# Where GpSimd multiplies the first twelve heads' probabilities, in a fused cross-attention and feed-forward kernel

## The chip, the cores and the metric

One Trainium2 chip, one core. The time is device time in microseconds (us) of one execution of the whole program. TensorE (PE) does matmuls and transposes, ScalarE (ACT) activations and copies, VectorE (DVE) and GpSimd (POOL) elementwise work and reductions, SyncE (SP) issues the DMAs. Each engine works through its own list in order, and waits on semaphores.

## The reference

64 batches of 128 tokens by 128 features, each with a context of 77 keys by 96 features, 16 heads of 64:

```python
q, k, v = layernorm(x) @ Wq, ctx @ Wk, ctx @ Wv            # split into heads
x = x + softmax(q k^T / 8) v @ Wo + bo
# feed-forward: activations rounded per token to 127 steps, weights ternary
h = silu(bitlinear(layernorm(x), w_gate)) * bitlinear(layernorm(x), w_up)
x = x + bitlinear(h, w_down)
```

`bitlinear` scales each row by 127 over its largest magnitude, rounds it, and multiplies by weights rounded to -1, 0, 1.

## The kernel before

The weights of a head are folded once: scores are `x^T G` with G = (Wq Wk^T) ctx^T, made per head for a group of four batches at once (128 x 308, four times 77 keys), and the values are `V' = ctx (Wv Wo)`, kept in `vp_dram` and loaded again per batch (`vp`). Products that need full float32 are split into a lead (`g_hi`, fp32r) and a rest (`g_lo` = full minus lead), three matmuls each.

The program is one software pipeline of 68 steps, `for i in range(BATCHES + LAG)`. In step i these stages run side by side, each engine's order being the order in which its `step` function calls them:
- batch i: scores (PE, L1092 to L1096), row maximum (DVE, L793), shift into `prob` (DVE, L800), exponential (ACT, L555), row sums (DVE, L804) and reciprocals `rowrcp` (DVE, L809), and the multiplication of `prob` by them (POOL, L429). Heads 0 to 11 and 12 to 15 are handled apart: 924 and 308 elements per partition.
- batch i-1: transposes of `prob` (PE, L1050, which wait for both multiplications, `p_ready`), copies (ACT, L518), the product with `vp` (PE, L1068, into score bank 0), residual (DVE `add_y`, L822).
- batch i-2: second layernorm and rounding to `x2r` (DVE L746 to L776, POOL L436/439), its transpose (PE, L1106), gate and up products (PE, L1133, L1144), tanh (ACT, L587).
- batch i-3: gate times up (DVE L715, L721), maximum, `h_round` (DVE, L742: `hr = hh * hscale + ROUND`, 128 x 512 float32, SBUF to SBUF), `whole_h` (ACT, L581).
- batch i-4: transposes of `hw`, down product (PE, L1118), `add_down` (DVE, L833), after which the next scores may be written.
- the next group: four of its sixteen heads' G per step (PE `make_next_g`, L936 to L938; ACT `copy_next_g`, L502 lead and L526 `g_full`; POOL `split_next_g`, L422), until step 59. ACT makes the fourth copy after the second exponential. Two or three chunks of V per step (PE L1004 to L1006, ACT L534, SP store).

The layernorm statistics of coming batches (DVE L659, L663) are taken in the second and third of each four steps. The k of a step is its place among four, i % 4.

The end of a step's list on VectorE is: `x2_round`, sums of twelve heads, `add_y`, reciprocal of twelve (L809), `add_down` (waits for the down product), sums of four, `h_round` (L742), reciprocal of four (L809). GpSimd's whole list is in `step` at L462 to L481.

A rest of G is waited for by ScalarE's copy of the same buffer two heads on (L525), and, in the first step of a group, by the third matmul of the scores (L1095).

Of the kernel before, what the change touches and what calls it, by code (L numbers as in the profile page):

```python
# [77 lines left out]
def runs(b):  # L78
    return 0 <= b < BATCHES


def next_group(i):
    return i < BATCHES - GROUP
# [17 lines left out]
def steps(step):  # L101
    for i in range(BATCHES + LAG):
        step(i, i % TURN, i // GROUP, i // TURN)


def build(nc, x_d, xt_d, ctx_d, wq_d, wk_d, wv_d, wo_d, bo_d, wf_d, vp_d, out_d):
    with ExitStack() as stack:
# [264 lines left out]
        @block.gpsimd  # L372
        def _(pool):
            pool.memset(ident[:, :], 0.0).then_inc(consts, 1)
            pool.memset(mean_ones[:, :], 1.0 / (DIM * HIDDEN)).then_inc(consts, 1)
            pool.memset(minus_half[:, :], -0.5).then_inc(consts, 1)
            pool.memset(eps[:, :], EPS).then_inc(consts, 1)
            pool.wait_ge(consts, 4)
            pool.affine_select(out=ident[:, :], in_=ident[:, :], compare_op=ALU.not_equal, fill=1.0,
                               base=0, pattern=[[-1, 128]], channel_multiplier=1).then_inc(ident_ready, 1)  # L380
            pool.wait_ge(ident_ready, 1)
            pool.tensor_copy(ident_bf[:, :], ident[:, :]).then_inc(ident_ready, 1)

            def norm_rstd(g, p):
                pool.wait_ge(mv1_done, g * GROUP + GROUP)
                pool.tensor_tensor(rstd1[:, p, :], mv1[:, p, :, 1], eps[:, :], ALU.add).then_inc(var1_done, 1)
                pool.wait_ge(var1_done, g + 1)
                pool.tensor_tensor(rstd1[:, p, :], rstd1[:, p, :], minus_half[:, :], ALU.pow)\
                    .then_inc(rstd1_done, 1)

            def xt_rest(g, p):
                pool.wait_ge(xt_hi_done, g + 1)
                pool.tensor_tensor(xt_lo[:, p, :, :], xt_in[:, :, :], xt_hi[:, p, :, :].bitcast(F32),
                                   ALU.subtract).then_inc(xt_split, 1)

            def add_bias(p):
                pool.tensor_tensor(xb[:, p, :, :], x_in[:, p, :, :],
                                   bo[:, :].unsqueeze(1).broadcast_to([128, GROUP, DIM]), ALU.add)\
                    .then_inc(xb_done, 1)

            def ctx_lo_part(g, p):
                cols = slice(p * GCOLS, (p + 1) * GCOLS)
                pool.wait_ge(ctx_hi_done, g + 1)
                pool.tensor_tensor(ctx_lo[:, cols], ctx_in[:, p, :], ctx_hi[:, cols].bitcast(F32), ALU.subtract)\
                    .then_inc(ctx_split, 1)

            ctx_lo_part(0, 0)
            norm_rstd(0, 0)
            xt_rest(0, 0)
            ctx_lo_part(1, 1)  # L410
            pool.wait_ge(bo_loaded, 16)
            add_bias(0)

            def step(i, j, g, turn):
                k, p = j % GROUP, (j // GROUP) % 2

                def split_next_g(n):
                    if next_group(i):
                        pool.wait_ge(g_copied, i * GH + n + 1)
                        h = k * GH + n  # L420
                        lo, hi = (t[:, 1 - p, :, h * KEYS:(h + 1) * KEYS] for t in (g_lo, g_hi))
                        pool.tensor_tensor(lo, g_full[:, n % 2, :].rearrange("p (b k) -> p b k", b=GROUP),  # L422
                                           hi.bitcast(F32), ALU.subtract).then_inc(g_split, 1)

                def probabilities(n, h0, h1):
                    if runs(i):
                        pool.wait_ge(rcp_done, i * 2 + n + 1)
                        part = prob[:, j % 2, h0:h1, :]
                        pool.tensor_tensor(part, part, rowrcp[:, j % 2, h0:h1].unsqueeze(2)  # L429
                                           .broadcast_to([128, h1 - h0, KEYS]), ALU.mult).then_inc(p_ready, 1)  # L430

                def second_rstd():
                    b, r = i - 2, j % 2
                    if runs(b):
                        pool.wait_ge(mv2_done, b + 1)
                        pool.tensor_tensor(rstd2[:, r:r + 1], mv2[:, r, 1:2], eps[:, 0:1], ALU.add)\  # L436
                            .then_inc(var2_done, 1)
                        pool.wait_ge(var2_done, b + 1)
                        pool.tensor_tensor(rstd2[:, r:r + 1], rstd2[:, r:r + 1], minus_half[:, 0:1], ALU.pow)\
                            .then_inc(rstd2_done, 1)  # L440

                def second_scales():
                    b, r = i - 2, j % 2
                    if runs(b):
                        pool.wait_ge(xstep_done, b + 1)
                        if i >= 4:
                            pool.wait_ge(up_used, b - 1)
                        pool.tensor_tensor(fdeq[:, r, :], wdeq[:, 0:2], xstep[:, r:r + 1].broadcast_to([128, 2]),
                                           ALU.mult).then_inc(fdeq_done, 1)
                        pool.wait_ge(fdeq_done, b + 1)  # L450
                        pool.tensor_tensor(hdeq[:, r:r + 1], fdeq[:, r, 0:1], fdeq[:, r, 1:2], ALU.mult)\
                            .then_inc(hdeq_done, 1)

                def hidden_scale():
                    b, q = i - 3, (j + 1) % 2
                    if runs(b):
                        pool.wait_ge(hstep_done, b + 1)
                        if i >= 5:
                            pool.wait_ge(down_added, b - 1)
                        pool.tensor_tensor(ddeq[:, q:q + 1], wdeq[:, 2:3], hstep[:, q:q + 1], ALU.mult)\  # L460
                            .then_inc(ddeq_done, 1)
                split_next_g(0)  # L462
                second_rstd()
                split_next_g(1)
                if next_group(i):
                    if k == 0:
                        norm_rstd(g + 1, 1 - p)
                    elif k == 2:
                        xt_rest(g + 1, 1 - p)
                        if next_group(i + GROUP):  # L470
                            ctx_lo_part(g + 2, p)
                    elif k == 3:
                        if i >= GROUP:
                            pool.wait_ge(y_added, i - 3)
                        add_bias(1 - p)
                split_next_g(2)
                hidden_scale()
                second_scales()
                split_next_g(3)
                probabilities(0, 0, 12)  # L480
                probabilities(1, 12, HEADS)  # L481

            steps(step)

        @block.scalar
# [746 lines left out]
```

## Time and profile before

| | |
|---|---|
| median of 3 runs | 684.49 us (684.01 to 685.23) |
| profiled execution | 681.06 us, span 679.5 us |
| mean granted TensorE clock | 0.986 |

| engine | busy us | share of the span | instructions |
|---|---|---|---|
| PE | 636.8 | 94% | 4538 |
| DVE | 609.7 | 90% | 1637 |
| ACT | 567.2 | 83% | 1274 |
| POOL | 495.4 | 73% | 778 |

Busy time counts an instruction from its start to its end, also when it stands still inside. Matmuls overlap, and their ends are modelled.

### The profile page before, as it was taken

The page shows a single profiled execution, that of the slowest core. Times are in us where ns is not written, and L with a number is a line of the kernel's source. Part 1 is how long each engine was busy: PE and PEld are TensorE (multiplying, and loading weights), DVE is VectorE, ACT ScalarE, POOL GpSimd, SP SyncE. Part 2 cuts the span into 40 slices and gives each one's busy share as a digit, 9 for nine tenths or more (in the row PEclk, how much of TensorE's full clock was granted, in tenths as well). Part 3 has the DMA queues.
Part 4 walks back from the last instruction along what each step waited for, and adds up shares of the span by engine and source line. Part 5 has one row for each costly group of instructions (what it writes and reads, how often), then busy time and mean ns, then how long its engine had stood idle before and what let it go on. Part 6 is the DMA issues. An engine that isn't in the chain of part 4 may idle for free.

```text
span 679.5 us, 15066 instructions
## 1 busy us (share of the span) xinstructions
PE 636.8 (94%) x4538; PEld 557.8 (82%) x4538; DVE 609.7 (90%) x1637; ACT 567.2 (83%) x1274; POOL 495.4 (73%) x778
## 2 busy tenths in 40 slices
PE   8799999999999999999999999999999999999763
PEld 7578889888888888888888888888888888887551
DVE  5948999999999999999999999999999999999995
ACT  5668889989888898989889898988989898887543
POOL 1557888797878878787977878787778878876340
PEclk9989999999999999999999999999999999999996
DMA  6455556455365645546564553656455464545210
GB/s 219 125 151 152 172 146 176 137 160 156 106 181 158 191 125 154 156 111 183 147 189 136 151 158 106 175 149 188 134 156 162 117 180 123 167 137 147 70 54 16
DMA packets 172303, 98.88 MB, mean 146 GB/s; under 512 B 5824, under 2 KB 165440, under 8 KB 172224
## 3 DMA queue, kind: packets, MB, share of 16 engines
q1 hardware_dynamic: 172224, 97.93, 50.5%
q8 instruction: 38, 0.62, 0.4%
q14 instruction: 41, 0.34, 0.2%
HBM read 53.34 MB, written 44.56 MB: 144 GB/s over the span
## 4 chain that ended last, share of the span: by engine, by line
PE 39%; ACT 17%; DVE 16%; POOL 14%; issue 11%; DMA 1%; SPq 0%; DVEq 0%; ACTq 0%
PE score_ps L1068 11%; POOL prob L429 10%; PE free_ps L1050 7%; POOL g_lo L422 4%; ACT prob L555 4%; ACT g_hi L502 3%; PE v_ps L1004 3%; ACT g_full L526 3%; PE v_ps L1006 2%; PE v_ps L1005 2%; ACT prob_t L518 2%; ACT vst L534 2%; DVE hbuf L721 2%; DVE hmax L726 2%; PE score_ps L1092 2%
## 5 line engine op out<-in xcount | busy, mean ns | idle before, releaser
L422 POOL TENSOR_TENSOR g_lo<-g_full,g_hi 128x308 fp32r<-128x308 f32 x240 | 196.3, 818 | 117.1 <-ACT g_full L526 117.1
L429 POOL TENSOR_TENSOR prob<-prob,rowrcp 128x924 f32<-128x924 f32 (+1 forms) x128 | 158.3, 1254 | 7.7 <-DVE rowrcp L809 7.7
L1068 PE MATMUL score_ps<-vp,prob_t 128*128 128x128 f32 (+1 forms) x1280 | 153.7, 275 | 4.2 <-DVE prob L800 4.2
L1068 PEld LDWEIGHTS score_ps<-vp,prob_t 128*128 128x128 f32 (+1 forms) x1280 | 147.9, 192 | 4.9 <-DVE prob L800 4.9
L518 ACT ACTIVATE prob_t<-free_ps 128x512 f32<-128x512 f32 (+1 forms) x192 | 95.8, 531 | 33.2 <-PE free_ps L1050 32.7
L804 DVE TENSOR_REDUCE rowsum<-prob 128x12 f32<-128x924 f32 (+1 forms) x128 | 100.7, 786 | 8.3 <-ACT prob L555 8.0
L793 DVE TENSOR_REDUCE rowmax<-score_ps 128x12 f32<-128x924 f32 (+1 forms) x128 | 101.0, 789 | 7.6 <-PE score_ps L1096 7.6
L555 ACT ACTIVATE prob<-prob,rstd 128x924 f32<-128x924 f32 (+1 forms) x128 | 103.1, 806 | 4.0 <-DVE prob L800 4.0
L1050 PE MATMUL free_ps<-ident,prob 128*128 128x128 f32 (+1 forms) x640 | 93.0, 275 | 12.9 <-POOL prob L429 12.7
L800 DVE TENSOR_TENSOR prob<-score_ps,rowmax 128x924 f32<-128x924 f32 (+1 forms) x128 | 101.0, 789 | 0.1
L534 ACT ACTIVATE vst<-v_ps 122x512 f32<-122x512 f32 (+1 forms) x158 | 95.3, 603 | 5.8 <-PE v_ps L1006 5.8
L1050 PEld LDWEIGHTS free_ps<-ident,prob 128*128 128x128 f32 (+1 forms) x640 | 68.9, 138 | 22.2 <-issue 13.9
L502 ACT ACTIVATE g_hi<-free_ps 128x308 fp32r<-128x308 f32 x120 | 50.8, 423 | 26.2 <-PE free_ps L938 26.1
L1004 PE MATMUL v_ps<-wp_hi,ctx_hi 96*122 96x512 f32 (+1 forms) x158 | 68.5, 433 | 3.6 <-ACT vst L534 3.6
L1092 PE MATMUL score_ps<-g_hi,xt_hi 128*128 128x462 f32 (+1 forms) x192 | 68.5, 357 | 0.7 <-DVE out_sb L833 0.7
L1093 PE MATMUL score_ps<-g_hi,xt_lo 128*128 128x462 f32 (+1 forms) x192 | 67.5, 352 | 0.0
L1096 PE MATMUL score_ps<-g_lo,xt_hi 128*128 128x462 f32 (+1 forms) x192 | 67.4, 351 | 0.0
L1006 PE MATMUL v_ps<-wp_hi,ctx_lo 96*122 96x512 f32 (+1 forms) x158 | 62.8, 398 | 0.0
L1005 PE MATMUL v_ps<-wp_lo,ctx_hi 96*122 96x512 f32 (+1 forms) x158 | 62.8, 397 | 0.0
L502 ACT ACTIVATE g_hi<-g_ps 128x308 fp32r<-128x308 f32 x124 | 53.2, 429 | 4.8 <-PE g_ps L938 4.8
L526 ACT ACTIVATE g_full<-g_ps 128x308 f32<-128x308 f32 x120 | 52.3, 436 | 0.0
L936 PE MATMUL g_ps<-ctx_hi,at_hi 96*128 96x308 f32 x124 | 49.0, 395 | 2.0 <-DVE g_lo L685 2.0
(119 smaller groups left out, 1534.5 us busy)
## 6 DMA issues: line engine op xcount, KB each, us to landing
vp<-vp_dram SPq DMA_DIRECT2D x64, 576.0 KB, 4.5
vp_dram<-vst SPq DMA_DIRECT2D x64, 308.0 KB
vp_dram<-vst SPq DMA_DIRECT2D x32, 256.0 KB
vp_dram<-vst SPq DMA_DIRECT2D x32, 180.0 KB
xt_in<-xt_dram SPq DMA_DIRECT2D x16, 256.0 KB, 4.4
x_in<-x_dram SPq DMA_DIRECT2D x16, 256.0 KB, 4.7
vp_dram<-vst SPq DMA_DIRECT2D x32, 128.0 KB
out_dram<-out_sb SPq DMA_DIRECT2D x16, 256.0 KB, 4.6
```

Of the source, the lines that this page charges most:

```text
L422: pool.tensor_tensor(lo, g_full[:, n % 2, :].rearrange("p (b k) -> p b k", b=GROUP), hi.bitcast(F32), ALU.subtract).then_inc(g_split, 1)
L429: pool.tensor_tensor(part, part, rowrcp[:, j % 2, h0:h1].unsqueeze(2) .broadcast_to([128, h1 - h0, KEYS]), ALU.mult).then_inc(p_ready, 1)
L502: act.activation(g_hi[:, p, :, h * KEYS:(h + 1) * KEYS], bank_[:, 0:GCOLS] .rearrange("p (b k) -> p b k", b=GROUP), ACT.Copy).then_inc(g_h ...
L518: act.activation(prob_t[:, c0:c1, :], PT_BANK[n][:, 0:(c1 - c0) * TOKENS] .rearrange("p (c t) -> p c t", t=TOKENS), ACT.Copy).then_inc(pt_ ...
L534: act.activation(vst[0:rows, n // 2, n % 2 * 512:(n % 2 + 1) * 512], SETUP[v_bank(tv * V_FILLS + f)][0:rows, :], ACT.Copy).then_inc(v_copi ...
L555: act.activation(part, part, ACT.Exp, scale=rstd1[:, p, k:k + 1]).then_inc(exp_done, 1)
L793: dve.tensor_reduce(out=mx, in_=ps, axis=AX.X, op=ALU.max).then_inc(max_done, 1)
L800: dve.tensor_tensor(pr, ps, mx_b, ALU.subtract).then_inc(s_shifted, 1)
L804: dve.tensor_reduce(out=rowsum[:, q, h0:h1], in_=prob[:, q, h0:h1, :], axis=AX.X, op=ALU.add).then_inc(sum_done, 1)
L1004: pe.matmul(out, hi, whi, start=True, stop=False)
L1050: last = pe.transpose(PT_BANK[n][0:P_ROWS[c], (c - c0) * TOKENS:(c - c0 + 1) * TOKENS], prob[:, 1 - q, :, :].rearrange("p h k -> p (h k)") ...
L1068: last = pe.matmul(y_ps, prob_t[0:P_ROWS[c], c, :], vp[0:P_ROWS[c], s, c, :], start=(c == 0), stop=(c == P_CHUNKS - 1))
```

## The change

In GpSimd's list, `probabilities(0, 0, 12)`, the multiplication of the first twelve heads (128 x 924), moves from behind `split_next_g(3)` to ahead of it. The one of the last four heads stays behind it. Nothing else changes: the same instructions with the same waits.

```diff
                 hidden_scale()
                 second_scales()
+                probabilities(0, 0, 12)
                 split_next_g(3)
-                probabilities(0, 0, 12)
                 probabilities(1, 12, HEADS)
```

## Rows read from the trace of the kernel before

**Rows 1.** Stretch: us, busy us (count) of PE, PEld, DVE, ACT, POOL; clock, DMA.
```profile
311.39:350.69 39.30, 38.57 (x280) 34.15 (x280) 36.43 (x101) 35.13 (x82) 31.67 (x49) 1.00 0.54 153
625.50:655.06 29.56, 21.71 (x152) 16.76 (x150) 29.35 (x71) 15.49 (x28) 11.24 (x21) 1.00 0.29 82
75.40:586.80 511.40, 501.35 (x3617) 443.56 (x3616) 474.01 (x1302) 456.38 (x1042) 411.36 (x637) 1.00 0.54 152
586.80:625.50 38.70, 37.54 (x273) 32.56 (x272) 35.53 (x94) 33.21 (x74) 27.44 (x43) 1.00 0.50 140
```

**Rows 2.** Waits in total: us, times, longest us.
```profile
POOL g_lo L422 <- ACT g_full L526: 117.1, 80, 5.4
...
DVE out_sb L833 <- PE score_ps L1118: 28.7, 45, 2.7
...
PE free_ps L1050 <- POOL prob L429: 12.7, 33, 2.9
```

**Rows 3.** Chain that ended last, a part: start us, us, what.
```profile
313.55 2.36 POOL prob L429 x2
316.05 1.06 PE free_ps L1050 x8
```

**Rows 4.** DVE, steps 28 to 31: start us, us, instruction, [idle before].
```profile
311.39 0.22 DVE L809 RECIPROCAL rowrcp<-rowsum 128x12 f32<-128x12 f32 x1
...
312.43 0.48 DVE L742 TENSOR_SCALAR hbuf<-hbuf,hscale 128x512 f32<-128x512 f32 x1
...
321.08 0.22 DVE L809 RECIPROCAL rowrcp<-rowsum 128x12 f32<-128x12 f32 x1
...
322.70 0.48 DVE L742 TENSOR_SCALAR hbuf<-hbuf,hscale 128x512 f32<-128x512 f32 x1
...
323.63 0.69 DVE L715 SCALAR_TENSOR_TENSOR hbuf<-hbuf,free_ps 128x512 f32<-128x512 f32 x1 [0.18 <-ACT hbuf L587]
...
331.63 0.22 DVE L809 RECIPROCAL rowrcp<-rowsum 128x12 f32<-128x12 f32 x1
...
332.34 0.48 DVE L742 TENSOR_SCALAR hbuf<-hbuf,hscale 128x512 f32<-128x512 f32 x1
...
339.60 1.12 DVE L804 TENSOR_REDUCE rowsum<-prob 128x12 f32<-128x924 f32 x1 [0.38 <-ACT prob L555]
...
340.83 0.22 DVE L809 RECIPROCAL rowrcp<-rowsum 128x12 f32<-128x12 f32 x1
...
342.60 0.48 DVE L742 TENSOR_SCALAR hbuf<-hbuf,hscale 128x512 f32<-128x512 f32 x1
```

**Rows 5.** POOL, rests ahead of the multiplications in steps 29 and 30, and a pair.
```profile
322.09 0.79 POOL L422 TENSOR_TENSOR g_lo<-g_full,g_hi 128x308 fp32r<-128x308 f32 x1 [2.22 <-ACT g_full L526]
322.83 2.59 POOL L429 TENSOR_TENSOR prob<-prob,rowrcp 128x924 f32<-128x924 f32 x2
...
332.40 1.07 POOL L422 TENSOR_TENSOR g_lo<-g_full,g_hi 128x308 fp32r<-128x308 f32 x1 [1.35 <-ACT g_full L526]
```

**Rows 6.** DVE and POOL in step 62, where no G is split.
```profile
645.20 0.22 DVE L809 RECIPROCAL rowrcp<-rowsum 128x12 f32<-128x12 f32 x1
...
645.91 1.60 DVE L742 TENSOR_SCALAR hbuf<-hbuf,hscale 128x512 f32<-128x512 f32 x1
...
645.49 1.74 POOL L429 TENSOR_TENSOR prob<-prob,rowrcp 128x924 f32<-128x924 f32 x1 [1.47 <-DVE rowrcp L809]
```

**Rows 7.** All engines: reciprocal of step 27, last rest matmul of step 28.
```profile
301.55 0.22 DVE L809 RECIPROCAL rowrcp<-rowsum 128x12 f32<-128x12 f32 x1
...
304.85 0.30 PE L1096 MATMUL score_ps<-g_lo,xt_hi 128*128 128x308 f32 x1
```

**Rows 8.** One line, DVE: ns min/median/max, first and last start.
```profile
L742 DVE TENSOR_SCALAR hbuf<-hbuf,hscale x64: 474/478/1603, 66.7 to 673.3; 128x512 f32<-128x512 f32 x64
```

## The prediction

> **What bounds the kernel now.** I read the page first, then the stretches: TensorE is busy nearly everywhere, at the full granted clock (1.00, 2.4 GHz), through the steady part [rows 1]. So I looked for the little it waits, and for the engine behind it. The list of waits has three entries that concern the change [rows 2]: GpSimd sits 117.1 us waiting for ScalarE's copy `g_full`, most of it ahead of a fourth rest of G; TensorE waits 12.7 us, 33 times, for GpSimd's probabilities ahead of the transposes (L1050); VectorE waits 28.7 us for TensorE's down product (L833). The chain of waits then shows the link that the change attacks: two multiplications of probabilities from 313.55, and the transposes at 316.05 right behind them [rows 3].
>
> The steady state repeats every four steps: steps 28 to 31 take 39.30 us from one L809 of twelve heads to its fourth successor, with TensorE busy 38.57 and VectorE 36.43 [rows 1, 4]. So TensorE has 0.7 us to win per four steps, and VectorE is only 2.9 us from being the bound itself. The next question is what an earlier multiplication does to VectorE.
>
> **What the change does, step by step.** GpSimd's first multiplication (924 elements) needs only the reciprocal L809 of the first twelve heads. Call the start of that reciprocal s.
>
> 1. Start. Before, GpSimd stood in front of the fourth rest until ScalarE's copy came: 2.22 us idle ahead of 322.09, while the reciprocal had started at 321.08 [rows 4, 5]. Now it starts as in the last four steps, where there is no G to split: reciprocal 645.20, multiplication 645.49, so s + 0.29; it takes 1.74 and ends at s + 2.03 [rows 6]. GpSimd is free by then: it was idle from 319.87 (s was 321.08) and, with 1.35 us ahead of 332.40, from 331.05 (s was 331.63) [rows 5].
>
> 2. The fourth rest moves behind it. It starts when the multiplication is over, near s + 2.0, and takes 0.79; the second multiplication (a pair is 2.36, the big one 1.74 of it, so some 0.65 [rows 3, 6]) ends near s + 3.7 even with 0.25 lost in between. Before, it ended at 322.83 + 2.59 = 325.42, s + 4.34 [rows 4, 5]. So TensorE's wait for the probabilities goes: at most 12.7 us; by count 28 of the 33 waits can lie in the even steps 4 to 58, 10.8 us. Who waits for the rest of G: ScalarE's second `g_full` of the next step and, once in four steps, the third score matmul. That matmul (L1096) of step 28 started at 304.85, where s of step 27 was 301.55 [rows 7], so at s + 3.30; the rest will be there near s + 2.03 + 0.25 + 0.79 = s + 3.07, before it was 1.80 in step 29. I price this at 0: 0.23 us are left over. Upper bound 0.2 us per four steps, should the signal take that long; below nothing it can't go, as the rest gets only later.
>
> 3. What starts to collide. VectorE's L742 (`h_round`, 128x512 f32, SBUF to SBUF) comes soon after s. It takes 0.478 us in the median but 1.603 at most [rows 8]. A long one stands at 645.91: it is issued while the big multiplication runs from 645.49 to 647.23, and ends only at 647.51, 0.28 after it [rows 6]. In the steady steps the same L742 meets at most the end of a rest of G (322.09 to 322.88 against L742 from 322.70) and stays at 0.48, while GpSimd's next instruction is stretched: the pair to 2.59 from 2.36, and in step 30, where L742 came first, the rest to 1.07 from 0.79 [rows 3 to 5]. Each keeps the other out, and who started first goes first. The moved multiplication now starts first in every step. So L742 ends at s + 2.31 (645.20 to 647.51) or later in every step.
>
> The Trainium skill says the same of order: in "SBUF — State Buffer", Who interferes with whom, issue order and not the shape decides who is blocked, for the whole instruction. Its section SBUF: two separate sides puts the restart at some 115 ns behind the holder's end; with a whole L742 of 0.48 behind that, the end would be s + 2.6, which would add about 0.3 us to each step, some 17 us in all. The row at 645.91 shows 0.28 from release to end, so the row decides and this is not in the sum.
>
> 4. What that costs [rows 4]. From s to L742's end: 1.52 in step 28 (311.39 to 312.91), 2.10 in step 29, 1.19 in step 30, 2.25 in step 31. At 2.31 each that is +0.79, +0.21, +1.12, +0.06, together 2.18. Steps 29 and 31 lose little only because VectorE waited for TensorE between s and L742. That is the important point: this wait lies inside the blocked stretch, so it can't pay back what steps 28 and 30 lose. What can is only a wait between L742's end and the next s. There the rows show 0.18 (L715 at 323.63, for ScalarE) and 0.38 (L804 at 339.60, for ScalarE's exponential). I let both go when VectorE is late, since ScalarE's work hangs on TensorE, which has been relieved.
>
> From L742's end to the next s: 8.17, 8.45, 8.01, 7.61 (321.08 − 312.91, 331.63 − 323.18, 340.83 − 332.82, 350.69 − 343.08). Without the two waits 8.17 + 8.27 + 7.63 + 7.61 = 31.68. With 4 × 2.31 = 9.24 the four steps take 40.92 us, VectorE without a gap that another engine could fill. The last steps are an independent check: there VectorE is busy 29.35 of 29.56 us, 9.85 a step for three steps, with TensorE busy only 21.71, for it has no G and no V to make [rows 1]. Four of those and the statistics of two steps (8.17 − 7.61 = 0.56 each) give 40.5, the lower bound. Keeping both waits gives 41.48, the upper. I take 40.92: it comes from the steps themselves.
>
> Does TensorE still fit? It needs 38.57 of 40.92, so it falls behind VectorE and its earlier start at the transposes is given back as waiting for `x2r`, the shifted scores and `down_added`. ScalarE (`hw`, L581, waits for L742) and GpSimd are busy 35.13 and 31.67 of 39.30 and have room [rows 1].
>
> 5. The sum. Steps 4 to 55 are 13 such rounds in 511.40 us, 39.34 each [rows 1]: 13 × (40.92 − 39.34) = +20.5. Steps 56 to 59, without statistics, took 38.70 [rows 1] and would take 4 × 9.85 = 39.4: +0.7. Step 3 has the first L742 (66.7 [rows 8]), where the pipeline is not yet full: between 0 and the 1.12 of step 30, I take +0.6. Steps 0 to 2 have no L742 and steps 60 to 63 no rest of G: 0. Together +21.8 us.
>
> The profiled execution took 681.06 us (span 679.5), so it would become 702.9; the three timed runs lie at 684.49 in the median, 0.5% above it, and there the forecast is 706.3.
>
> **Rivals.**
>
> A, faster. The end of TensorE's waiting is the whole effect, because the blocked L742 hides in VectorE's waits for TensorE. For it: L833 waited 28.7 us in all [rows 2], no less than 13 × 2.18 = 28.3, and steps 29 and 31 would lose only 0.27 by themselves. Against it: point 4, the wait lies between s and L742, and steps 28 and 30 come to L742 at once. It decides where s to L742's end is 2.31 anyway in every step. Time: 684.5 − 10.8 = 673.7, with 671.8 as the end.
>
> B, no change or a little slower. The gain of up to 0.7 us per four steps and a half-hidden loss cancel: VectorE's delay of steps 28 and 30 is caught up in 29 and 31. At a net −0.2 to +0.3 per round, 682 to 689. The same point 4 speaks against it.
>
> C, much slower. L742 loses not only to the multiplication but also to the rest of G right behind it (0.79). At 322.88 it got in between two GpSimd instructions [rows 4, 5], so this should not happen. If it did: 57 × 0.79 = 45 more, 751.
>
> D, the change does nothing, as the reciprocal comes later than ScalarE's copy. No: s is 321.08 and 331.63, the rests start at 322.09 and 332.40 [rows 4, 5], so the multiplication, at s + 0.29, starts ahead of both. If it did nothing: 684.5.
>
> **Chances.** Forecast 0.84, A 0.05, B 0.06, C 0.03, D 0.02. The forecast's bounds: 40.5 gives 13 × 1.2 + 0.7 = +16.3, 700.8; 41.48 gives 13 × 2.14 + 0.7 + 1.1 = +29.6, 714.1, which needs both waits to survive a late VectorE and is unlikely. Range 700 to 712. What a measurement can tell here is about 0.2%, 1.4 us. Faster A and part of B: 0.06; the same: 0.03; slower: 0.91.
>
> **What the changed profile would show.** L742 at a median near 1.6 us in the steps in which VectorE comes straight from L809 (never under 0.48), ending 0.28 behind the multiplication; the big multiplication at 1.74 in all steps and starting 0.29 after L809; a rest of G that starts late and a bit stretched; four steps in 40.9 us, VectorE busy to over 99% and above TensorE's share; TensorE's wait for L429 gone, and waits for VectorE (`x2r`, L800) in its place; last four steps as before. It is wrong if L742 stays near 0.5, or if VectorE still shows waits behind L742.

## The result, and the profile after

The changed kernel takes 703.72 us in the median of 4 runs (702.67 to 704.91), the kernel before 684.68 (684.01 to 685.23): 1.0279 times, 95% interval 1.0259 to 1.0299, or 19.0 us slower. The forecast was 706.3 in 700 to 712.

The page of the changed kernel, its span, busy times and the heads of the chain that ended last:

```profile
span 702.5 us, 15066 instructions
...
PE 653.8 (93%) x4538; PEld 561.3 (80%) x4538; DVE 648.1 (92%) x1637; ACT 566.0 (81%) x1274; POOL 499.0 (71%) x778
...
DVE 57%; issue 22%; PE 18%; ACT 1%; DMA 1%; DVEq 1%; POOL 0%; SPq 0%
DVE hbuf L742 10%; DVE rowsum L804 9%; PE score_ps L1068 6%; DVE hbuf L721 6%; DVE hmax L726 6%; DVE prob L800 6%; DVE rowmax L793 3%; DVE score_ps L757 2%; DVE bst L659 2%; DVE rowrcp L809 2%; DVE bst L746 2%; DVE mv L751 2%; DVE x2r L776 2%; PE v_ps L1004 1%; PE score_ps L1118 1%
```

ScalarE and GpSimd are as busy as before within 4 us. VectorE has 38 us more (609.7 before), and its instructions are the same ones; L742 alone went from 35.2 to 77.8 us. TensorE's busy time has grown by 17.0 with the same 4538 instructions; its ends are modelled, and no run here isolates that. The chain that ended last has changed engine: it now runs over VectorE (57%), with L742 as its largest entry, and GpSimd has left it (0%).

L742 alone, in ns (minimum, median, maximum), to set beside [rows 8]:

```profile
L742 DVE TENSOR_SCALAR hbuf<-hbuf,hscale x64: 476/1432/1687, 69.2 to 696.3; 128x512 f32<-128x512 f32 x64
```

Four steps of VectorE, start and us, the answers to [rows 4]:

```profile
322.81 0.22 DVE L809 RECIPROCAL rowrcp<-rowsum 128x12 f32<-128x12 f32 x1
...
323.65 1.48 DVE L742 TENSOR_SCALAR hbuf<-hbuf,hscale 128x512 f32<-128x512 f32 x1
...
325.31 0.66 DVE L715 SCALAR_TENSOR_TENSOR hbuf<-hbuf,free_ps 128x512 f32<-128x512 f32 x1
...
333.29 0.22 DVE L809 RECIPROCAL rowrcp<-rowsum 128x12 f32<-128x12 f32 x1
334.01 0.35 DVE L833 SCALAR_TENSOR_TENSOR out_sb<-score_ps,ddeq,x 128x128 f32<-128x128 f32 x1 [0.50 <-PE score_ps L1118]
...
334.66 0.94 DVE L742 TENSOR_SCALAR hbuf<-hbuf,hscale 128x512 f32<-128x512 f32 x1
...
343.78 0.22 DVE L809 RECIPROCAL rowrcp<-rowsum 128x12 f32<-128x12 f32 x1
...
344.49 1.60 DVE L742 TENSOR_SCALAR hbuf<-hbuf,hscale 128x512 f32<-128x512 f32 x1
...
353.64 0.22 DVE L809 RECIPROCAL rowrcp<-rowsum 128x12 f32<-128x12 f32 x1
...
355.10 0.85 DVE L742 TENSOR_SCALAR hbuf<-hbuf,hscale 128x512 f32<-128x512 f32 x1
```

and GpSimd beside the first of them, the answers to [rows 5]:

```profile
323.11 1.73 POOL L429 TENSOR_TENSOR prob<-prob,rowrcp 128x924 f32<-128x924 f32 x1 [1.47 <-DVE rowrcp L809]
324.80 0.98 POOL L422 TENSOR_TENSOR g_lo<-g_full,g_hi 128x308 fp32r<-128x308 f32 x1
325.75 0.69 POOL L429 TENSOR_TENSOR prob<-prob,rowrcp 128x308 f32<-128x308 f32 x1
```

In these steps the multiplication starts 0.29 or 0.30 behind the reciprocal, and L742 ends 0.29 behind the multiplication in the first: 323.65 + 1.48 = 325.13 against 323.11 + 1.73 = 324.84. L742's length, 0.85 to 1.60, only says how early it asked; its end lies 2.31 or 2.32 behind the reciprocal's start, in each step from 3 to 63. L742 is served ahead of the rest of G (324.80), which is stretched to 0.98.

The waits, in us in total, times and the longest, beside [rows 2]:

```profile
POOL prob L429 <- DVE rowrcp L809: 100.1, 68, 2.4
ACT hw L581 <- DVE hbuf L742: 41.7, 48, 1.5
...
PEld score_ps L1068 <- DVE prob L800: 20.1, 32, 1.6
DVE out_sb L833 <- PE score_ps L1118: 19.1, 31, 2.7
...
PE score_ps L1106 <- DVE x2r L776: 11.9, 27, 2.6
...
PE free_ps L1050 <- POOL prob L429: 5.5, 4, 2.9
```

TensorE's wait for the probabilities has gone from 33 times to 4, all from 650 us on, where no G is made; these 4 were there before as well. In its place TensorE waits for VectorE's shift (L800) and for `x2r`, and ScalarE for L742. Four steps and three of the last ones, with the busy times of the engines in the order of [rows 1]:

```profile
322.81:363.50 40.69, 39.49 (x282) 34.10 (x280) 39.10 (x102) 34.99 (x81) 31.87 (x49) 1.00 0.52 148
647.02:676.58 29.56, 21.72 (x151) 16.76 (x150) 29.35 (x70) 15.50 (x28) 11.26 (x21) 1.00 0.29 80
```

The round of four steps takes 40.69 us against 39.30, and VectorE's idle time in it has fallen from 2.87 to 1.59. The last steps are as they were, 29.56.

### The profile page after: what moved, and what is told of

It is laid out like the page before. It is cut to its first block, busy times and chain, and to the rows that moved or that the text cites. A ratio compares the mean times of both kernels' runs of the same rounds, so it can differ in the third digit from the quotient of the medians.

```text
span 702.5 us, 15066 instructions
## 1 busy us (share of the span) xinstructions
PE 653.8 (93%) x4538; PEld 561.3 (80%) x4538; DVE 648.1 (92%) x1637; ACT 566.0 (81%) x1274; POOL 499.0 (71%) x778
## 4 chain that ended last, share of the span: by engine, by line
DVE 57%; issue 22%; PE 18%; ACT 1%; DMA 1%; DVEq 1%; POOL 0%; SPq 0%
DVE hbuf L742 10%; DVE rowsum L804 9%; PE score_ps L1068 6%; DVE hbuf L721 6%; DVE hmax L726 6%; DVE prob L800 6%; DVE rowmax L793 3%; DVE score_ps L757 2%; DVE bst L659 2%; DVE rowrcp L809 2%; DVE bst L746 2%; DVE mv L751 2%; DVE x2r L776 2%; PE v_ps L1004 1%; PE score_ps L1118 1%
## 5 line engine op out<-in xcount | busy, mean ns | idle before, releaser
L429 POOL TENSOR_TENSOR prob<-prob,rowrcp 128x924 f32<-128x924 f32 (+1 forms) x128 | 155.6, 1216 | 100.1 <-DVE rowrcp L809 100.1
L422 POOL TENSOR_TENSOR g_lo<-g_full,g_hi 128x308 fp32r<-128x308 f32 x240 | 200.2, 834 | 31.3 <-ACT g_full L526 28.4
L1068 PE MATMUL score_ps<-vp,prob_t 128*128 128x128 f32 (+1 forms) x1280 | 158.9, 280 | 11.8 <-DVE prob L800 11.8
L804 DVE TENSOR_REDUCE rowsum<-prob 128x12 f32<-128x924 f32 (+1 forms) x128 | 100.3, 784 | 3.1 <-ACT prob L555 3.1
L800 DVE TENSOR_TENSOR prob<-score_ps,rowmax 128x924 f32<-128x924 f32 (+1 forms) x128 | 101.1, 790 | 0.1
L1050 PEld LDWEIGHTS free_ps<-ident,prob 128*128 128x128 f32 (+1 forms) x640 | 71.6, 139 | 8.4 <-DVE hbuf L715 6.6
L742 DVE TENSOR_SCALAR hbuf<-hbuf,hscale 128x512 f32<-128x512 f32 x64 | 77.8, 1215 | 0.0
L581 ACT ACTIVATE hw<-hbuf 128x512 bf16<-128x512 f32 x64 | 40.5, 632 | 42.5 <-DVE hbuf L742 41.7
L1096 PE MATMUL score_ps<-g_lo,xt_hi 128*128 128x462 f32 (+1 forms) x192 | 69.6, 363 | 0.0
```

Of the source, the lines that this page charges most:

```text
L742: dve.tensor_scalar(hr, hh, hscale[:, e:e + 1], ROUND, ALU.mult, ALU.add).then_inc(h_rounded, 1)
L800: dve.tensor_tensor(pr, ps, mx_b, ALU.subtract).then_inc(s_shifted, 1)
L804: dve.tensor_reduce(out=rowsum[:, q, h0:h1], in_=prob[:, q, h0:h1, :], axis=AX.X, op=ALU.add).then_inc(sum_done, 1)
L1050: last = pe.transpose(PT_BANK[n][0:P_ROWS[c], (c - c0) * TOKENS:(c - c0 + 1) * TOKENS], prob[:, 1 - q, :, :].rearrange("p h k -> p (h k)") ...
L1068: last = pe.matmul(y_ps, prob_t[0:P_ROWS[c], c, :], vp[0:P_ROWS[c], s, c, :], start=(c == 0), stop=(c == P_CHUNKS - 1))
```

## The experiments

A round is four steps, as above, taken from the start of one reciprocal of twelve heads to its fourth successor and averaged over steps 4 to 55; it was 39.33 us before and 40.71 after. The ratios are to the kernel before on the same chip (684.72 us for e1 to e4, 684.25 for e5 to e8, 684.84 for e9 and e10).

**Is it L742, and that it is kept out?** The first two kernels replace L742 by an operation of the same length that does something else; the rounding of the hidden row is left out, so their output is not the reference's, and the buffer is cleared once at the start (not shown).

```diff
-                    dve.tensor_scalar(hr, hh, hscale[:, e:e + 1], ROUND, ALU.mult, ALU.add).then_inc(h_rounded, 1)
+                    dve.tensor_reduce(out=hr[:, 0:1], in_=hh[:, 0:320], axis=AX.X, op=ALU.max).then_inc(h_rounded, 1)
```

In the changed kernel:

> The changed kernel, with L742 replaced by a row maximum over 320 of the 512 columns, an operation of about the same 0.48 us; the rounding of the hidden row is left out. Theory (L742 is kept out by GpSimd's big multiplication): a reduction is not kept out, it takes 0.48 in every step, VectorE's least is 31.4 + 4 x 1.2 = 36.2 us per four steps, TensorE bounds again at about 38.6, and the time falls to 673 to 679, 5 to 11 below the same replacement in the kernel before. Rival (the fourth rest of G, now about 1.1 us later after the reciprocal, holds up TensorE and ScalarE): the time stays at 700 to 705.

In the kernel before:

> The kernel before with the same replacement. Both theories: VectorE gains nothing, GpSimd loses the 0.2 us by which L742 stretched it, so TensorE's wait for the probabilities shrinks by up to 0.2 in two of four steps: 678 to 685.

Measured: e1 667.88 us (0.9772, interval 0.9738 to 0.9806), round 38.61; e2 673.31 us (0.9845, 0.9822 to 0.9867), round 38.82. The replacement (L746 in these two sources), in e1 and then in e2, in ns:

```profile
L746 DVE TENSOR_REDUCE hbuf<-hbuf x64: 471/475/479, 66.5 to 659.0; 128x1 f32<-128x320 f32 x64
```

```profile
L746 DVE TENSOR_REDUCE hbuf<-hbuf x64: 471/475/480, 68.6 to 664.9; 128x1 f32<-128x320 f32 x64
```

It takes 0.47 to 0.48 in all 64 steps, also where the multiplication runs beside it. Without the clash the change is no longer 19.0 us slower but faster, by 5.4 in the medians. Not all of the 5.4 is in the steps: the rounds give 13 x 0.20 = 2.7 and steps 56 to 59 give 0.4, while 1.7 lies ahead of the first reciprocal (33.5 us in e1, 35.2 in e2), where the granted clock from 17 to 27 us was 1.00 in e1's profiled execution and 0.83 in e2's. So the slowdown is L742's blocking. The rival of the late rest of G has fallen: in e1 the rest still starts 1.99 behind the reciprocal, as in the changed kernel, and ends at 2.79, against 1.6 to 2.0 in e2.

Both times lie under what I expected. The reason is in e2: L742 had cost something in the kernel before as well. There it stretched GpSimd's rest or multiplication by 0.2 to 0.28 [rows 3 to 5], and that link stood on the chain [rows 3]. Taking it away gave 0.51 per round, and the last steps, where L742 took 1.60, became shorter too: 26.2 in place of 29.6 from step 60 to 63.

**Can L742 be moved out of the way?** Nothing is left out here. In the changed kernel L742 goes ahead of the reciprocal of twelve:

```diff
                 add_y()
+                if hidden:
+                    h_round()
                 if scores:
                     s_reciprocal(0, 0, 12)
...
-                if hidden:
-                    h_round()
```

> The changed kernel with L742 moved on VectorE from behind the sums of four heads to just ahead of the reciprocal of twelve (L809), so that it is over before the big multiplication can start. Nothing is left out. Theory: L742 at 0.48 in all steps, the probabilities about 0.4 us later than they could be but still ahead of TensorE, VectorE under 37.5 us per four steps, time 673 to 680, faster than both kernels. Rival of the late rest of G: about 703, less nothing, since the rest is 0.4 us later still.

The same in the kernel before:

> The kernel before with L742 just ahead of the reciprocal of twelve, nothing else. Theory: L742 was hardly blocked there, so nothing is won on VectorE; the 0.2 us that L742 cost GpSimd's rest or multiplication goes, and the reciprocal, 0.4 later, is still ahead of the rest of G that GpSimd does first: 678 to 685. It tells how much of the e3 kernel's gain belongs to the change.

Measured: e3 677.31 us (0.9902, 0.9881 to 0.9923), round 39.02, as expected; e7 675.79 us (0.9876, 0.9857 to 0.9896), round 39.00. L742 in e3 and then in e7, in ns, and GpSimd of e7 in step 30, where before the rest took 1.07 [rows 5]:

```profile
L742 DVE TENSOR_SCALAR hbuf<-hbuf,hscale x64: 472/477/486, 68.9 to 669.4; 128x512 f32<-128x512 f32 x64
```

```profile
L742 DVE TENSOR_SCALAR hbuf<-hbuf,hscale x64: 474/477/487, 68.5 to 668.7; 128x512 f32<-128x512 f32 x64
```

```profile
332.89 0.79 POOL L422 TENSOR_TENSOR g_lo<-g_full,g_hi 128x308 fp32r<-128x308 f32 x1 [1.56 <-ACT g_full L526]
333.63 2.39 POOL L429 TENSOR_TENSOR prob<-prob,rowrcp 128x924 f32<-128x924 f32 x2
```

L742 never exceeds 0.49, the rest is back at 0.79, and both kernels beat both originals. In e7 TensorE waits for the probabilities only in the last steps:

```profile
PE free_ps L1050 <- POOL prob L429: 3.9, 4, 2.8
```

So an end of TensorE's waits in the steps with G, which the change bought at a loss, is had by moving L742 alone, with GpSimd's order untouched. Of e7's 8.5 us the rounds give 13 x 0.33 = 4.3, and steps 60 to 63 give 3.0 (26.6 against 29.6), as L742 had stood still there in the kernel before. The expectation of e7 (678 to 685) had left these last steps out and was missed.

**One place further up.** L742 between L776 and the sums of twelve heads, in the kernel before (e9) and in the changed one (e10):

```diff
+                if hidden:
+                    h_round()
                 if scores:
                     s_sum(0, 0, 12)
...
-                if hidden:
-                    h_round()
```

> The kernel before with L742 between x2_round (L776) and the sums of twelve heads, so that it also fills VectorE's waits for ScalarE's exponential. Nothing is left out. Theory: as with L742 ahead of the reciprocal (39.00 us per four steps, 675.8), less up to the 0.16 and 0.18 us that VectorE waited there for the exponential in two of four steps: 671 to 676. If TensorE's 38.57 us already sets the end there, no difference: 675 to 677.

> The same place of L742, with the big multiplication ahead of the fourth rest as in the changed kernel. Theory: with L742 out of the way the change has nothing left to win, since the probabilities already come before TensorE asks, and the later rest of G costs at most 0.2 us per round: within 2 us of the e9 kernel, on either side. If the early multiplication were worth TensorE's whole former wait, 5 to 10 us less than the e9 kernel; if the late rest mattered, over 3 us more.

Measured, in the median of 5 runs each: e9 675.54 us (0.9879, 0.9858 to 0.9901), round 38.98; e10 675.94 us (0.9882, 0.9862 to 0.9901), round 39.02. Both as expected, of e9 the branch in which TensorE already sets the end. e9 is no different from e7, and the two GpSimd orders are no different from each other. Where L742 is out of the way at this place, it does not matter whether GpSimd multiplies before or behind the rest.

**Does each step pay, and is it paid back?** The big multiplication goes ahead of the rest in half of the steps only (edit against the changed kernel):

```diff
-                probabilities(0, 0, 12)
+                if k % 2 == 0:
+                    probabilities(0, 0, 12)
                 split_next_g(3)
+                if not k % 2 == 0:
+                    probabilities(0, 0, 12)
```

> The big multiplication is ahead of the fourth rest only in steps with even k (0 and 2), where L742 comes 0.5 to 0.8 us behind the reciprocal; in the others it stays behind. Theory: L742 is blocked in these steps (2.31 from s), free in the odd ones, VectorE's least is 31.4 + 2 x 2.31 + 2 x 1.19 = 38.4 us per four steps, about TensorE's 38.6, so the round is 38.6 to 39.6: the loss is caught up in the odd steps, 676 to 688. If every step of the change costs the same quarter of the 19 us: 694.

and with `k % 2 == 1` in both conditions:

> The big multiplication is ahead of the fourth rest only in steps with odd k (1 and 3), where VectorE waits 0.75 and 0.90 us for TensorE ahead of L742. Theory: L742 loses 0.21 and 0.06 there, VectorE has slack in the other steps, and TensorE's waits for the probabilities stand behind the even steps and stay: 683 to 688. If every step costs the same: 694.

Measured: e5 696.86 us (1.0191, 1.0173 to 1.0210), round 40.24; e6 685.31 us (1.0021, 1.0004 to 1.0037), round 39.34. The odd steps cost next to nothing, as expected. The even steps cost two thirds of the whole, and my expectation of 676 to 688 was wrong. VectorE in e5, an even and an odd step (three lines of the source lie ahead of those of the other kernels, so L812 is the reciprocal, L836 the down sum, L745 the rounding):

```profile
339.68 0.22 DVE L812 RECIPROCAL rowrcp<-rowsum 128x12 f32<-128x12 f32 x1
...
340.39 1.60 DVE L745 TENSOR_SCALAR hbuf<-hbuf,hscale 128x512 f32<-128x512 f32 x1
...
349.54 0.22 DVE L812 RECIPROCAL rowrcp<-rowsum 128x12 f32<-128x12 f32 x1
350.35 0.35 DVE L836 SCALAR_TENSOR_TENSOR out_sb<-score_ps,ddeq,x 128x128 f32<-128x128 f32 x1 [0.59 <-PE score_ps L1121]
...
351.00 0.48 DVE L745 TENSOR_SCALAR hbuf<-hbuf,hscale 128x512 f32<-128x512 f32 x1
```

VectorE still waits 0.59 for TensorE in the odd step, though the rounding had ended 1.1 later behind the reciprocal of the even one (2.31) than in the kernel before (1.19). Most of that wait is not slack. TensorE itself had waited for VectorE's shift in this step:

```profile
346.33 2.50 PE L1071 MATMUL score_ps<-vp,prob_t 128*128 128x128 f32 x20 [0.26 <-DVE prob L803]
```

From there it went on without a wait through the `x2r` transpose, a G and a chunk of V to the down product at 349.91, so VectorE's wait for that product moves with VectorE. From the reciprocal to L745's end it is 1.94 here and 1.85 in the other odd step, not the 1.19 that I had put in. Two blocked and two such steps make 31.4 + 2 x 2.31 + 1.85 + 1.94 = 39.8, near the 40.24 measured. It also says why rival B of the prediction, in which the odd steps catch up, did not come true.

**Work into the blocked stretch.** L742 behind the reciprocal of four:

```diff
                 if scores:
                     s_sum(1, 12, HEADS)
-                if hidden:
-                    h_round()
                 if scores:
                     s_reciprocal(1, 12, HEADS)
+                if hidden:
+                    h_round()
```

> The changed kernel with L742 and the reciprocal of four heads (L809) exchanged on VectorE. Theory: L742 still ends 0.28 us behind the big multiplication, and the reciprocal's 0.09 us now lies inside the blocked stretch: 58 x 0.09 = 5 less in the steps where VectorE is the bound, 698 to 700. Rival of the late rest of G: 703 to 704, as nothing of it moves.

Measured: 700.45 us (1.0234, 1.0207 to 1.0262), just above the 698 to 700 expected; round 40.45, 0.26 less than the changed kernel's 40.71 where 4 x 0.09 = 0.36 were expected. One of the last steps, 61, also took 10.96 for 9.86, with VectorE waiting 1.08 for TensorE's product; why was not followed. The direction and the end of L742 are as the theory has it (342.14 + 2.31 = 344.45):

```profile
342.14 0.22 DVE L809 RECIPROCAL rowrcp<-rowsum 128x12 f32<-128x12 f32 x1
...
343.06 1.39 DVE L742 TENSOR_SCALAR hbuf<-hbuf,hscale 128x512 f32<-128x512 f32 x1
```

And L742 (here L744) moved on, behind `h_silu` of the next step (shortened: `h_round` gets its step as an argument, and `h_times_up` waits for it on VectorE):

```diff
                 if hidden:
                     h_silu()
+                if runs(i - 4):
+                    h_round(i - 1, (e + 1) % 2)
...
-                if hidden:
-                    h_round()
```

> The changed kernel with L742 moved the other way, into the next step's list behind h_silu (L715), so that VectorE does the reciprocal of four, the statistics and h_silu while GpSimd multiplies. Theory: L742 starts about 1.8 us behind the reciprocal of twelve and ends at 2.3 as in the changed kernel, but some 0.9 us of VectorE's work now lies in the blocked stretch: VectorE under 37.5 us per four steps, 674 to 685 unless ScalarE's and TensorE's use of the rounded row is late. Rival of the late rest: 703.

Measured: 707.80 us (1.0347, 1.0330 to 1.0364), round 41.05: the slowest of all, and my expectation of 674 to 685 fell. VectorE, GpSimd and ScalarE around one of them:

```profile
326.26 0.91 DVE L744 TENSOR_SCALAR hbuf<-hbuf,hscale 128x512 f32<-128x512 f32 x1
```

```profile
324.40 1.73 POOL L429 TENSOR_TENSOR prob<-prob,rowrcp 128x924 f32<-128x924 f32 x1 [0.91 <-DVE rowrcp L811]
326.09 0.80 POOL L422 TENSOR_TENSOR g_lo<-g_full,g_hi 128x308 fp32r<-128x308 f32 x1
```

```profile
327.20 0.63 ACT L581 ACTIVATE hw<-hbuf 128x512 bf16<-128x512 f32 x1 [1.58 <-DVE hbuf L744]
327.74 0.41 ACT L502 ACTIVATE g_hi<-g_ps 128x308 fp32r<-128x308 f32 x1
```

Two things happen. L744 asks at 326.26, when the multiplication has just ended and the rest of G has taken over, so in this step the rest keeps it out, until 326.89 and 0.28 more; in the next step it asks later still and the multiplication of four heads keeps it out (0.80), and in the other two of four it is not kept out (0.48). And ScalarE's `hw` (L581), the last of ScalarE's list for a step, waits 1.58, 86.1 us in the whole run. Behind it wait the next step's copies of G, and behind these TensorE (its next G, L938 in this source), whose weight loads wait for them 47.2 us in all, against 10.4 in the changed kernel:

```profile
PEld g_ps L938 <- ACT g_full L526: 47.2, 57, 1.5
```

VectorE is busy 37.87 of 41.00 us in a round of e8, so it no longer sets the time there; how the loss divides between the two was not isolated. I had weighed VectorE's time and not the queue behind the instruction that waits for it.

## Why the prediction came out as it did

The mechanism was right and the sum a little too high: +21.8 predicted, +19.0 measured. Term by term:

- **Start of the multiplication, end of the rest, end of the second multiplication.** Predicted s + 0.29, s + 3.07, s + 3.7; measured 0.30, 2.97 (324.80 + 0.98 − 322.81), 3.63. The rest's lateness was priced at 0, and e10 against e9, 0.4 us apart, leaves no visible cost.
- **End of L742.** Predicted s + 2.31; measured 2.31 or 2.32 in each step. Who is kept out is set by who asked first: L742 took 1.60 where it asked behind the multiplication, while in step 30 of the kernel before, where it came at 332.34 and the rest at 332.40, it took 0.48 and the rest 1.07 for 0.79 [rows 4, 5]. By the Trainium skill's rule in "SBUF — State Buffer", Who interferes with whom, the order of issue decides who blocks; the trace agrees. The 115 ns in the Trainium skill's "SBUF — State Buffer", SBUF: two separate sides, stand there for a DMA whose descriptors GpSimd writes, behind a VectorE copy. My estimate of s + 2.6 carried them over to L742 and put its whole 0.48 behind them; the measured 2.31 does not bear that out.
- **The round.** Predicted 40.92, measured 40.71 over 13 rounds: 13 x 1.37 = +17.8 in place of +20.5. This is the term that was mis-sized. From L742's end to the next reciprocal it was 8.16, 8.18, 7.55, 7.55, together 31.4, not 31.68. I had taken off only the idle time that the rows print, 0.18 and 0.38. An idle gap costs more, since instructions that follow without one overlap; the two gaps explain 0.16 of the 0.24. L715 starts 0.18 behind the start of L746 now (325.13 to 325.31) and 0.45 before (323.18 to 323.63), 0.27 less for a printed 0.18; and L804 starts 0.27 behind L776 (352.15 to 352.42) where it was 0.72 before (338.88 to 339.60), 0.45 less for a printed 0.38.
- **The last steps with G, and the start.** Steps 56 to 59: predicted 39.4, measured 39.42 (607.60 to 647.02). Steps 0 to 4: +0.57 (41.92 to 42.49), predicted +0.6. With the round this makes 17.8 + 0.7 + 0.6 = 19.1, beside the measured 19.0.
- **TensorE's wait.** It went, but 12.7 − 5.5 = 7.2 us of it, not 10.8: the four waits that stay are long ones, and a share by count was too crude. It did not enter the sum.
- **Rivals.** A: wrong as it stood; e1 against e2 shows what would be left of it without the block, 5.4 us in the medians and some 3 us in the steps, and with L742 moved away it is nothing that shows (e10 against e9). B: fell, see e5. C: did not happen in the changed kernel, since L742 asks during the multiplication and is served before the rest; in e8, where it asks later, it did in one step of four.
- **What the profile would show.** L742's median was to be near 1.6; it is 1.43, because in the odd steps VectorE still waits for TensorE and asks later. I had VectorE busy to over 99% of the round; it is 39.10 of 40.69, 96%. L833's waits for TensorE remain, 0.50 us in step 29 and 0.59 in step 31, so VectorE was not without gaps as the sum had it; both lie inside the blocked stretch, where they cost nothing. Behind L742 no wait is left in these steps, as the sum needs it.

What stays open: why the round of e7, e9, e3 and e10 stays at 39.0 while e1 reaches 38.6 was not isolated; TensorE is busy 38.59 of 38.97 in e7.

The spans of the two profiled executions differ by 23.0 us, more than the medians' 19.0. Of the rest, 2.4 us lie ahead of the reciprocal of step 0 (33.5 before, 35.9 after), where TensorE's granted clock is 0.66 from 17 to 27 us in the changed kernel's execution and 1.00 in the other's, and 1.5 us behind the reciprocal of step 63, where the clock of the first 6 us was 0.85 against 1.00. By the clock I take both for a difference of one execution from another and no part of the change; this was not tested by itself.

## What to carry to other kernels

Before an instruction of GpSimd is moved, look at which VectorE instruction will then run beside it, and compare that instruction's minimum and maximum duration in the profile: here a spread of 0.48 to 1.60 at one shape was the sign that something kept it out, and the few places where it was long gave the price of making that the rule. Blocking did not show as idle time: it hid in the busy time of the blocked engine (L742's 35.2 us became 77.8). Moving the blocked instruction to where the other engine is idle was worth more here than the reordering that I had in mind (675.8 us against 703.7 and 684.7), but look for who stands behind it in every queue.

## What the runs showed of the hardware

- A VectorE `tensor_scalar` of 128x512 float32 from SBUF to SBUF took 0.48 us alone, and with a GpSimd `tensor_tensor` already running ended 0.28 to 0.29 us behind that one, whatever its own start. A `tensor_reduce` over 320 columns of the same buffer at the same place took 0.47 to 0.48 in all steps (e1).
- Among waiting instructions the one that asked first was served: L742, asking during the multiplication, got in ahead of GpSimd's next instruction, which was stretched from 0.79 to 0.98; asking 0.17 after that one had started (e8), it waited for its end too.
- VectorE instructions without a gap between them mostly overlapped by 0.06 to 0.09 us, and a removed gap gave back a little more than its printed length (0.27 for 0.18, 0.45 for 0.38).
